# Two attentions in tiles of 32 rows by 32 columns, and epsilon inside the variance aggregate

**Profile.** One profiled execution on the slowest core, in us unless ns is written; L12 is line 12 of the kernel. 1 busy time (PEld: TensorE's weight loads), 2 busy tenths in 40 slices (PEclk: granted clock), 3 DMA queues, 4 the chain that ended last, 5 costly groups with the idle time before them and its releaser, 6 DMA issues.

```text
span 141.2 us, 2513 instructions; the slowest of 8 cores (138.5 to 141.2 us)
## 1 busy us (share of the span) xinstructions
PE 124.8 (88%) x949; PEld 95.2 (67%) x949; DVE 68.5 (48%) x200; ACT 61.0 (43%) x181; POOL 27.5 (20%) x39
## 2 busy tenths in 40 slices
PE   7999869989998999999999998996977858799960
PEld 2343537745854589899999993983566746489950
DVE  0047743533564463111020115465899999438762
ACT  3053321641635158541706600589868874022110
POOL 1011005303301500000000001005999640100001
PEclk9999999999999999999999999997799999999995
DMA  3799999999999999999840000000000000000000
GB/s 92 161 294 295 293 251 292 247 312 378 279 359 347 330 329 296 232 218 223 200 132 0 5 0 0 0 0 5 0 0 0 5 0 0 5 0 0 0 0 28
DMA packets 5181, 19.78 MB, mean 140 GB/s; under 512 B 969, under 2 KB 1618, under 8 KB 4466
## 3 DMA queue, kind: packets, MB, share of 16 engines
q1 hardware_dynamic: 5170, 19.63, 48.9%
HBM read 19.53 MB, written 0.10 MB: 139 GB/s over the span
## 4 chain that ended last, share of the span: by engine, by line
PE 45%; issue 18%; DVE 10%; DMA 9%; POOL 8%; ACT 4%; SPq 4%; POOLq 0%; ACTq 0%
PE bank L339 44%; DMA late<-in_tok_w 9%; POOL w L1350 5%; DVE w L1198 3%; SPq L307 2%; POOL rstd L1299 2%; DVE w L1210 1%; ACT early L793 1%; DVE st L975 1%; SPq L306 1%; ACT early L804 1%; POOL w L1345 1%; DVE h L980 1%; DVE pmT L1059 0%; PE bank L517 0%
## 5 line engine op out<-in xcount | busy, mean ns | idle before, releaser
L339 PE MATMUL bank<-const-bfloat16-1.0 128*128 128x512 bf16 x77 | 23.4, 433 | 0.9 <-PEq L1453 0.8
L1299 POOL TENSOR_TENSOR rstd<-ve,half_neg 128x1 f32<-128x1 f32 x7 | 3.9, 564 | 75.9 <-DVE ve L985 64.4
L830 ACT ACTIVATE he<-bank,cst 128x128 f32<-128x128 f32 x48 | 13.2, 374 | 12.5 <-PE bank L339 12.5
L339 PE MATMUL bank<-h2T,w 128*128 128x128 f32 (+1 forms) x192 | 18.6, 281 | 0.0
L339 PEld LDWEIGHTS bank<-h2T,w 128*128 128x128 f32 (+1 forms) x192 | 17.2, 189 | 1.2 <-issue 0.2
L339 PE MATMUL bank<-w,cst 128*128 128x128 f32 x96 | 13.6, 287 | 4.6 <-DVE w L1210 4.4
L1350 POOL TENSOR_TENSOR w<-b_sb,w 128x512 f32<-128x512 f32 x12 | 15.1, 1280 | 11.7 <-ACT b_sb L874 11.6
L339 PE MATMUL bank<-w,he 128*128 128x192 f32 x96 | 16.1, 326 | 0.0
L339 PEld LDWEIGHTS bank<-w,cst 128*128 128x128 f32 x96 | 11.5, 191 | 6.8 <-DVE w L1210 6.8
L339 PEld LDWEIGHTS bank<-w,he 128*128 128x128 f32 x96 | 15.5, 190 | 0.0
L1198 DVE TENSOR_TENSOR_SCAN w<-bank,w 128x512 f32<-128x512 f32 x12 | 14.6, 1219 | 1.7 <-POOL w L1350 1.7
(11 more groups left out here) (215 smaller groups left out, 158.8 us busy)
## 6 DMA issues: line engine op xcount, KB each, us to landing
w<-in_w SPq DMA_DIRECT2D x4, 1152.0 KB, 26.3
w<-in_w1a SPq DMA_DIRECT2D x4, 768.0 KB, 23.2
late<-in_tok_w SPq DMA_DIRECT2D x6, 480.0 KB, 9.7
late<-in_f SPq DMA_DIRECT2D x2, 864.0 KB, 26.2
w<-in_w1b SPq DMA_DIRECT2D x4, 384.0 KB, 23.4
qkv_w<-in_qkv SPq DMA_DIRECT2D x2, 432.0 KB, 16.8
f_w<-in_f SPq DMA_DIRECT2D x1, 864.0 KB, 28.1
xdt_wT<-in_xdt_wT SPq DMA_DIRECT2D x1, 576.0 KB, 14.2
```

The source lines that it names most:

```text
L339: return nc.tensor.matmul(o, l, r, start=first, stop=last)
L830: ins = act.activation(he[e % len(he)][:, m, :], HID[unit % len(HID)][:, k * T:(k + 1) * T], ACT.Gelu, bias=b1[:, e * HM + m:e * HM + m + 1])
L1299: G.tensor_tensor(rstd[:, n:n + 1], ve[:, n:n + 1], half_neg[:, n:n + 1], ALU.pow).then_inc(rstd_ready, 1)
```

**Starting point.**

- time before, median of 3 runs: 144.8 us (143.48 to 158.16)
- profiled execution, its time: 143.17 us
- its span on the slowest core: 141.2 us
- PE busy: 124.8 us (88%)
- DVE, ACT, POOL busy: 68.5, 61.0, 27.5 us
- mean duration of one record of the product with the values: 279 ns
- granted TensorE clock from 22 to 85 us: 1.00

**Computes.**

```python
# first attention: no softmax; q and k are divided by their L1 norm over the 16 tokens
q, k = _l1_normalize(q), _l1_normalize(k)
out = einsum('bhnd,bhde->bhne', q, einsum('bhnd,bhne->bhde', k, v))
h = _layernorm(h + out @ w_proj.T + b_proj)
# second attention: softmax
h = _ln(x, ln1_g, ln1_b)
att = softmax(einsum('bhqd,bhkd->bhqk', q, k) * hd ** -0.5, axis=-1)
x = x + einsum('bhqk,bhkd->bhqd', att, v) @ proj_w + proj_b
# every layer norm: (x - m) * rsqrt(v + EPS)
```

**Modification.** The head mask has two copies instead of six (`parity`: even or odd head of a pair), and the scores are taken per pair of heads in matmuls of 32 rows by 32 columns with 64 moving columns. The product with the values is taken per head and group of 32 tokens, from `pm` or `pmT` directly, without `pbd`. Four adjacent banks become one tensor, so that one instruction reads what lies in several. Copies move between ScalarE, VectorE and GpSimd. `bn_aggr` gets a third triple, a count of zero, a mean of zero and DIM * EPS, by which epsilon enters the variance; the addition goes.

```diff
 # TensorE, scores
-                pe.wait_ge(hx_ready, (2, 5)[n])
-                for g in range(4):
-                    for m in range(2):
-                        a = 32 * g
-                        ins = mm(scores[a:a + 32, m * HH * 32:(m + 1) * HH * 32], qk[:, 1, m, a:a + 32],
-                                 hx[:, m, :, a:a + 32], n == 0, n == 0 or m == 1)
+                pe.wait_ge(hx_ready, n + 1)
+                for m in range(2):
+                    for p in range(3):
+                        r = slice(32 * p, 32 * p + 32)
+                        for g in range(4):
+                            a = slice(32 * g, 32 * g + 32)
+                            ins = mm(B[4 + p][a, 64 * m:64 * (m + 1)], other[r, m, a], hx[r, m, :, a],
+                                     n == 0, n == 0 or m == 1)
...
 # TensorE, behind the scores (residual(1) stood ahead of them)
-                    keep_warm(2, B[5])
+                    keep_warm(2, B[1])
                 else:
+                    residual(1)
                     step_weights(1, B[0])
-                    keep_warm(3, B[5])
...
 # TensorE, product with the values
-                for h in range(HEADS):
-                    half, pair, k = h // HH, h % HH // 2, h % 2
-                    ins = mm(B[5][32 * pair:32 * pair + 32, half * T:(half + 1) * T], vx[:, h, :], pbd[:, h, :],
-                             k == 0, k == 1)
+                for half in range(2):
+                    if n == 1:
+                        pe.wait_ge(pm_turned, half + 1)
...
+                    for k in range(2):
+                        for p in range(3):
+                            h = half * HH + 2 * p + k
+                            for g in range(4):
+                                a = slice(32 * g, 32 * g + 32)
+                                ins = mm(B[3 + g][32 * p:32 * p + 32, 32 * half:32 * half + 32], vx[a, h, :],
+                                         (pm, pmT)[n][a, h, :], k == 0, k == 1)
...
 # ScalarE
-                act.activation(qk[:, 0, :, :], halves(B[1]), ACT.Copy).then_inc(qk_ready, 1)
-                act.wait_ge(qk_ready, n + 1)
-                for h in range((4, 2)[n]):
-                    ins = act.activation(hx[:, :, h, :], qk[:, 0, :, :], ACT.Copy,
-                                         scale=cst[0:HALF, C_HEAD + h:C_HEAD + h + 1])
+                for k in range(2):
+                    ins = act.activation(hx[:, :, k, :], halves(B[1]), ACT.Copy, scale=parity[0:HALF, k:k + 1])
...
 # first attention, mask: ScalarE (its part into pbd went likewise), VectorE
+                    for i in range(2):
+                        c = slice(i * SEQ, (i + 1) * SEQ)
+                        ins = act.activation(pm[:, :, :].rearrange("q (m p k) i -> q m p k i", m=2, p=3)[:, :, 2, :, c],
+                                             B[6][:, 0:4 * 32].rearrange("q (m k i) -> q m k i", m=2, k=2)[:, :, :, c],
+                                             ACT.Copy, scale=mask[:, i * SEQ:i * SEQ + 1])
-            for g in range(2):
-                r = slice(32 * g, 32 * g + 32)
-                V.tensor_tensor(pbd[r, :, r], B[3][r, 0:HEADS * 32].rearrange("p (h j) -> p h j", h=HEADS),
-                                mask[r, :].unsqueeze(1).broadcast_to([32, HEADS, 32]), ALU.mult).then_inc(pbd_ready, 1)
+            for p in range(2):
+                ins = V.tensor_tensor(pm[:, :, :].rearrange("q (m p k) i -> q m p k i", m=2, p=3)[:, :, p, :, :],
+                                      B[4 + p][:, 0:4 * 32].rearrange("q (m k i) -> q m k i", m=2, k=2),
+                                      mask.unsqueeze(1).unsqueeze(1).broadcast_to([P, 2, 2, 32]), ALU.mult)
...
 # second attention, VectorE: the maximum by halves, the sums ahead of the transposes, no copies into pbd
+                ch.link(V.tensor_reduce(most, scores_of(m), AX.X, ALU.max))
...
+                summed = ch.step(V.tensor_reduce(sums[:, hh], pm[:, hh, :], AX.X, ALU.add))
...
-            V.tensor_copy(pbd[0:32, :, 0:32], pmT[0:32, :, :]).then_inc(pbd_ready, 1)
...
 # norms
+            ch.step(V.memset(st[:, 6:8], 0.0))
+            ch.link(V.memset(st[:, 8:9], DIM * EPS))
...
-                ch.link(V.bn_aggr(mv[:, :], st[:, :]))
+                V.bn_aggr(mv[:, :], st[:, :]).then_inc(var_ready, 1)
+                dve.wait_ge(rstd_ready, norms[0])
...
-                V.tensor_scalar(ve[:, 0:1], mv[:, 1:2], EPS, None, ALU.add).then_inc(var_ready, 1)
```

More of the change, by code:

```diff
@@ L150, in tower @@
         xg_ring = sb("xg_ring", [RING_ROWS, RING, T])
-        hx = early[0:HALF, 0:2 * HH * T].rearrange("p (m h t) -> p m h t", m=2, h=HH)
-        pbd = early[:, 2 * HH * T:(2 * HH + HEADS) * T].rearrange("p (h t) -> p h t", h=HEADS)
+        hx = early[0:HALF, 0:4 * T].rearrange("p (m k t) -> p m k t", m=2, k=2)
+        parity = sb("parity", [P, 2])
         beta_parts = sb("beta_parts", [P, DIM])
@@ L165, in tower @@
         decay = sb("decay", [P, CH, STATE])
-        st = sb("st", [P, 6])
+        st = sb("st", [P, 9])
         mv = sb("mv", [P, 2])
@@ L175, in tower @@
         hT = sb("hT", [HALF, 2, T])
-        qk = sb("qk", [HALF, 2, 2, T])
+        other = sb("other", [HALF, 2, T])
         l1 = sb("l1", [HALF, 2, 2 * CI])
@@ L221, in tower, with by_quarter, scores_of @@
         h4T = sb("h4T", [HALF, 2, T])
-        B = [ctx.enter_context(nc.psum_tensor(f"bank{n}", [P, 512], F32)) for n in range(8)]
+        B = [ctx.enter_context(nc.psum_tensor(f"bank{n}", [P, 512], F32)) for n in range(3)]
+        mid = ctx.enter_context(nc.psum_tensor("mid", [P, 4 * 512], F32))
+        B += [mid[:, 512 * n:512 * (n + 1)] for n in range(4)]
+        B.append(ctx.enter_context(nc.psum_tensor("bank7", [P, 512], F32)))
+        quarters = mid[0:HALF, :].rearrange("p (g c) -> p g c", g=4)[:, :, 0:64].rearrange("p g (h i) -> p h g i", h=2)
+        def by_quarter(ap):
+            return ap.rearrange("p h (g i) -> p h g i", g=4)
+        def scores_of(m):
+            return mid[:, 512:].rearrange("q (p c) -> q p c", p=3)[:, :, 64 * m:64 * (m + 1)].rearrange(
+                "q p (k i) -> q p k i", k=2)
         HID = [B[2], B[3], B[4], B[0]]
@@ L253, in tower @@
         turned, turned_copied = signal("turned"), signal("turned_copied")
-        qk_mm, v_mm, qk_ready, other_ready, hx_ready, vx_ready = (signal(n) for n in (
-            "qk_mm", "v_mm", "qk_ready", "other_ready", "hx_ready", "vx_ready"))
+        parity_ready, first_summed = signal("parity_ready"), signal("first_summed")
+        qk_mm, v_mm, other_ready, hx_ready, vx_ready = (signal(n) for n in (
+            "qk_mm", "v_mm", "other_ready", "hx_ready", "vx_ready"))
         zeros = signal("zeros")
@@ L258, in tower @@
         rs_ready, rs_spread, rbc_ready = signal("rs_ready"), signal("rs_spread"), signal("rbc_ready")
-        s_mm, sm_in, sm_out, pbd_ready, pv_mm, o_ready, proj_mm = (signal(n) for n in (
-            "s_mm", "sm_in", "sm_out", "pbd_ready", "pv_mm", "o_ready", "proj_mm"))
+        inverse_ready = signal("inverse_ready")
+        s_mm, sm_in, sm_out, masked, pv_mm, o_ready, proj_mm = (signal(n) for n in (
+            "s_mm", "sm_in", "sm_out", "masked", "pv_mm", "o_ready", "proj_mm"))
         h1_ready, biased, taken = (signal(n) for n in ("h1_ready", "biased", "taken"))
@@ L344, in keep_warm, with turn @@
                     mm(bank_[:, :], warmth[:, 0:1].broadcast_to([P, P]), warmth[:, 0:1].broadcast_to([P, 512]))
-            def turn(src, sig):
-                for h, bank_ in ((0, B[0]), (1, B[7])):
+            def turn(src, sig, second):
+                for h, bank_ in ((0, B[0]), (1, second)):
                     nc.tensor.transpose(bank_[0:HALF, 0:T], src[:, h * HALF:(h + 1) * HALF], ident).then_inc(sig, 1)
@@ L437, in residual @@
                 pe.wait_ge(biased, n + 1)
-                mm(B[6][:, 0:DIM], ident, (h0b, h1b)[n][:, :], True, False)
+                mm(B[7][:, 0:DIM], ident, (h0b, h1b)[n][:, :], True, False)
             def attention(n):
-                values, scores = ((B[4], B[3]), (B[3], B[4]))[n]
                 if n == 0:
@@ L446, in attention @@
                 pe.wait_ge(h_ready, n + 1)
-                turn((h0, z)[n], turned)
+                turn((h0, z)[n], turned, B[3])
                 pe.wait_ge(qkv_in[n], 16)
-                keep_warm((3, 2)[n], B[5])
+                if n == 0:
+                    keep_warm(3, B[5])
+                else:
+                    for p in range(3):
+                        mm(B[4 + p][:, 0:4 * 32], ident, neg.unsqueeze(1).broadcast_to([P, 4, 32]), True, False)
                 pe.wait_ge(turned_copied, 2 * n + 2)
@@ L462, in attention @@
                 for kk in range(2):
-                    ins = mm(values[:, 0:DIM], hT[:, kk, :], qkv_w[n][:, kk, 2 * DIM:3 * DIM], kk == 0, kk == 1)
+                    ins = mm(B[3][:, 0:DIM], hT[:, kk, :], qkv_w[n][:, kk, 2 * DIM:3 * DIM], kk == 0, kk == 1)
                 ins.then_inc(v_mm, 1)
-                residual(n)
```

(127 more changed lines are left out.)

36 lines of the change are left out of this document (15 added, 21 removed).

**Estimate beforehand.** The prediction took the engine-to-engine chain through both attentions as the bound. Its terms, +0.9 + 0.2 - 0.8 = +0.3 us against executions near 143.2 to 144.8 us, gave 144.3 us, range 141.6 to 146.8 us.

**After the run.** Slower: a run takes 1.0% more time than it did.

The median of 20 runs is 145.12 us; beside them the kernel before took 143.5 us. The ratio is 1.010, with a 95% interval of 1.0073 to 1.0127: slower by 1%, clear of the noise but under 2%. The ratio leaves out the executions in which the cores of a die show a lower granted clock and take longer, such as those of 157.5 to 158.2 us before.

What follows compares the result with a forecast made beforehand.

Steps and rivals of the forecast that it cites:

- The path passes from engine to engine, so all that the attentions save or lose reaches the end: Both attentions, 24 to 49 us: engines hand over in turn, weights come early enough, so every saving or loss reaches the end.
- 48 and 96 small records cost 25 ns each, 2.1 us lost in the first attention: First attention on TensorE: scores take 1.45 us instead of 0.88, values 2.65 instead of 1.10, so 2.1 us lost.
- 0.9 slower: First attention, net: 0.3 us gained on the copy and 0.9 on the mask, against 2.1 us lost on TensorE.
- The bound of 34 ns: Values in the first attention: at most 34 ns per record; at that price the kernel would take 147 us.
- The mask takes 0.6 us instead of 1.46: First attention's mask: two full-height pieces take 0.6 us instead of 1.46 in 32-row slices, a gain of 0.9 us.
- The copy of the first projection leaves the path, 0.3 us gained: First attention: the 0.38 us copy goes off the path; about 0.3 us gained, since the second projection is then awaited.
- Second attention 0.2 us slower: Second attention: scores start about 0.5 us earlier, then lose 0.6; multiplication about 0.1 later; net 0.2 us slower.
- Four norms lose 0.2 us each: Four norms: each loses the epsilon addition, 0.16 us, and a handover of 0.04 us; 0.8 us gained in all.
- 13 ns per record and 141.6 us: Strongest case for faster: small tiles run side by side, TensorE loses only about 0.5 us in all, kernel takes 141.6 us.

**Why the prediction was wrong.**

**The main cause.** The change makes each attention shorter, but it doubles TensorE's instructions there (from 374 to 789 between the first attention's input and the input of the experts, from 1929 to 2344 in the whole kernel), and TensorE ran out of instructions. They arrive in packets of 16384 bytes, one per 256 instructions. With a block used up in 6 to 7 us while the DMA engines were full of weights (share 1.00 from 30 to 40 us), TensorE stood still at its instructions 699 and 955, for 1.50 and 2.93 us on the slowest core. With the expert weights and all later loads held back and nothing else altered (one run; the kernel then took 154.17 us, since the experts waited), no gap was left, and the stretch from the first attention's input to the input of the experts took 23.6 us on six cores and at most 24.0, against 26.5 before the change and 30.5 on the slowest core after it. So the gaps and what followed them cost that core 6.9 us, and the change's own gain was 2.9 us.

**The slowest core decides.** The core with gaps of 0.45 us ended at 137.0 us, below all eight cores of the kernel before (138.5 to 141.2); the core with 4.43 us ended at 143.0. In all 20 executions of the changed kernel the fastest core took at most 137.6 us and the slowest at least 141.6.

**The clock.** Of the 6.9 us, 4.4 are the gaps. Nearly all of the other 2.5 is TensorE at its lower level, 1.2 GHz instead of 2.4, after it had stood still. The other cores bear this out: one with gaps of 1.55 us, on which the clock did not fall, took 25.2 us for the stretch, just the 23.6 and its gaps, and the six on which it fell took 1.6 to 2.7 us more than 23.6 and their gaps. Windows of the slowest core after the change (busy PE, PEld, DVE, ACT, POOL, then granted clock, DMA share, GB/s):

```profile
40.00:46.00 6.00, 3.07 (x103) 2.15 (x102) 0.70 (x3) 1.12 (x3) 0.00 (x0) 0.79 0.96 299
46.00:54.00 8.00, 7.81 (x31) 5.19 (x30) 3.01 (x13) 1.01 (x4) 1.98 (x5) 0.73 1.02 330
```

The step weights took 3.00 us there instead of 2.10. The prediction had the clock in no term.

**"The path passes from engine to engine, so all that the attentions save or lose reaches the end": held.** On the slowest cores before and after, the stretch grew by 4.05 us, its start came 1.65 us earlier (it scatters over the cores, from 20.2 to 22.9 us before and from 20.6 to 22.2 after), and what followed it was 0.6 us shorter; together 1.8 us, the difference of the spans.

**"48 and 96 small records cost 25 ns each, 2.1 us lost in the first attention": failed, in sign.** That was the step that turned the forecast gain into a forecast loss. The 48 records took 0.72 us, the 96 took 1.01 us; less a tail of about 0.28 us that is 9 and 8 ns each. The bound of 34 ns, read from the 24 records of 1.10 us before the change, was only a bound; the price that I set under it had no row behind it. The first attention, from its input to its norm's statistics, took 8.88 us instead of 10.30: 1.4 us faster, where the prediction had 0.9 slower. By parts, from start to start: from the scores to the mask 0.76 us instead of 1.04, from the values' product to the copy behind it 1.05 instead of 1.16, so both got shorter where 0.6 and 1.5 us more were forecast. The Trainium skill, in "TensorEngine Tiling (Array Packing)", section Performance Considerations, gives each matmul an overhead of about 60 cycles; at 2.4 GHz that would be 25 ns (an estimate). The 8 to 9 ns measured here are the spacing of records that go to different tiles of the array in turn, and the sum needed that spacing; what one tile alone would take no run here shows.

**"The mask takes 0.6 us instead of 1.46": held.** It took 0.52, and the stretch from its start to the values' product 0.66 instead of 1.51. **"The copy of the first projection leaves the path, 0.3 us gained": right in kind, too large.** From the first projection's end to the scores it was 2.40 us instead of 2.55; VectorE waits 0.32 us for the second projection.

**"Second attention 0.2 us slower": failed twice.** With the expert weights held back it took 12.30 us from one norm's statistics to the next instead of 13.57: 1.3 us faster, by the same wrong price per record. As it ran, with gaps and the lower clock, it took 18.61 us on the slowest core. No term of the sum stood for instructions arriving late: this is the step that turned a gain into the measured loss.

**"Four norms lose 0.2 us each": held.** From the statistics to the power on GpSimd each of the four took 0.85 or 0.86 us and now takes 0.67 or 0.68, 0.7 us in all where 0.8 was forecast. The one behind the experts:

```profile
88.02 0.36 DVE st L995
88.43 0.20 DVE mv L997
88.70 0.56 POOL rstd L1306
```

**The other side, "13 ns per record and 141.6 us", was nearer with its price and still missed the time.** Measured were 8 to 9 ns. (By the prediction's own formula 13 ns leave TensorE about 1 us worse in all, not the 0.5 us it says; its 141.6 us follow from the 1 us.) The median of 145.12 us lies inside the range of 141.6 to 146.8 us, but by luck: two errors went opposite ways. The prediction was 3.8 us too pessimistic about the work in the attentions (2.7 gained where 1.1 lost was forecast), and had nothing for the gaps and their clock, 6.9 us on the slowest core, of which the early start of that core took back 1.65. Its direction was not settled either: the sum says 0.3 us slower, but 144.3 us lies 0.5 below the median of 144.8 that the kernel before had in three runs, which is slightly faster; beside 20 runs it had 143.5, and the change made it 1% slower.

**The rival that fell.** The gaps might have come from tiles of 32 rows or from the banks. With 25 tiny matmuls added far ahead, the single gap stood again at instruction 699, now inside the first attention's product with the values and 4.0 to 5.1 us long, and the kernel took 146.74 us. With 140 tiny matmuls added to the kernel before, which has no tile of 32 rows, a gap of 1.4 to 2.2 us opened at instruction 699 on every core, and it took 148.85 us. With bfloat16 operands, 288 instructions fewer, and the traffic as it was, there was no gap and the kernel took 138.45 us.

The Trainium skill, in "Runtime: NRT & Kernel Launch", section Instruction fetch mechanics, says that an engine refills in blocks of 16 KiB, 256 instructions, and that a crossing is "mostly hidden". The trace agrees on the block: packets of 16384 bytes, gaps 256 apart. It agrees on "hidden" only for the kernel before, whose blocks lasted 15 to 20 us from 13 to 51 us and left no gap; in the kernel after, the crossings cost up to 4.46 us of standstill.

**What stays open.** What a packet waits for behind the weights was not taken apart. On the six cores with a whole trace of the changed kernel, of the one with 25 tiny matmuls ahead, and of the kernel before with 140 more, the packet for instruction 699 began between 30.2 and 32.5 us, though the block before it began anywhere from 25.9 to 29.6 us; so the wait is no constant, and it fell to 0.7 to 1.7 us without the later weights. The norms alone were not run.

**What to carry to other kernels.**

Count the instructions of an engine as well as their durations: where, as here, 256 of them pass in 6 to 7 us and the DMA engines are full of prefetched weights, the instructions themselves can come late, and the profile shows it as "issue" in the middle of a run, with gaps 256 instructions apart. Many small float32 matmuls are cheap in time (8 ns a record here) but each leaves four instructions; a standstill can cost more than its length: on six of eight cores the clock of what followed fell too. Read all cores before a verdict: the one core in eight that hardly stood still shows what the change is worth without them.

**What the runs showed of the hardware.**

- Records of float32 matmuls in tiles of 32 by 32 followed each other every 8 to 9 ns (96 in 1.01 us, 48 in 0.72 us, less a tail of 0.28).
- The packet for instruction 699 began 0.7 to 1.7 us after the block before it when the weight traffic had stopped, and the two that TensorE waited for began 4.8 and 7.4 us after it on the slowest core of the kernel after. Where TensorE stood waiting there, its first instruction ran 1.5 us after the packet had landed (from 32.65 to 34.13 and from 42.44 to 43.93 us).
- 50 added instructions, ahead of the attentions and in a wait, made the kernel 1.5% slower relative to the one before (ratio 1.0255 against 1.010), because they moved a block's end into the densest run of matmuls.
